# Spreading the pad stores and the late routing over the expert tiles, and moving a projection to another PSUM bank

### What is the reference?

```python
h  = x @ W.T + (x @ A[i].T) @ Bm[i].T * s[i]            # per sequence, adapter i
x  = x + attention(h)                                   # 16 heads, causal
t  = x @ W2[j] + b2[j]                                  # per sequence, j of 16
top_val, top_idx = top_k(t @ router.T + rbias, 4); w = softmax(top_val)
g, u = split(t @ gate_up[e] + be_gu[e]); g = min(g, 7); u = clip(u, -7, 7)
y_e = ((u + 1) * g * sigmoid(1.702 * g)) @ down[e] + be_d[e]
out = x + sum over the 4 experts of w_e * y_e
```

### What does the change do?

The listing leaves out unchanged lines and blank lines.

- The load of tiles 24 to 31 stores two pad tiles behind each load; before, eight were stored behind the load of tiles 8 to 15 and eight behind that of 16 to 23.
- The conditioned input of batch i+1 is written to `bank[1]`, a bank of the scores, and waits for the mask of group 1; the wait for x1 and v moves behind it, to the key projection.
- The second scatter from the end (batch 14) and the last one (batch 15) go between adds 4 to 7 and 11 to 14 of the tiles; before, the first stood ahead of all adds and the second between adds 9 to 12.
- Choice, ranks, gates and the late plan are cut into smaller pieces and set behind tiles 4 to 18 on VectorE; tiles 16 to 23 are unrolled too.
- The first plan's last pieces move from step 14 into step 15 of the batches; the order of the seam on TensorE, ScalarE and VectorE changes.

```diff
@@ -41,7 +41,7 @@
...
 PLAN_STEP = EARLY_B + 2
-STATIC = 2 * RING
+STATIC = 3 * RING
 PADROWS = 128
...
@@ -188,6 +188,7 @@
...
         M = bank[6:8]
+        HB = bank[1]
         GU = bank[0:2]
...
@@ -344,20 +345,28 @@
...
+            def load_one(k, u, block):
+                wait(sp, s_added[u % 2], k * (RING // 2 * 16) + (u // 2 - 3) * 16)
+                sp.dma_start(xg[u], x_tiles[bass.ds(block, 1)].rearrange("o p w -> (o p) w")).then_inc(s_loaded[u], 16)
+
             def load(k):
...
                     if not isinstance(k, int) or RING * k + u < NT:
-                        wait(sp, s_added[u % 2], k * (RING // 2 * 16) + (u // 2 - 3) * 16)
-                        sp.dma_start(xg[u], x_tiles[bass.ds(v[u], 1)].rearrange("o p w -> (o p) w")).then_inc(s_loaded[u], 16)
-
-            def pad_behind(lo, hi):
-
-                _, v = nc.values_load_multi_w_load_instructions(
-                    first_pad[0:1, lo:hi], engines=(mybir.EngineType.SP,), min_val=0, max_val=TCOLS * 128 - 128,
+                        load_one(k, u, v[u])
+
+            def load_and_pad(k):
+
+                v = planned(mybir.EngineType.SP, 1, k, 0, RING, TCOLS - 1)
+                sp.wait_ge(s_tinit, 16)
+                sp.wait_ge(s_first_pad, 1)
+                _, behind = nc.values_load_multi_w_load_instructions(
+                    first_pad[0:1, 0:E], engines=(mybir.EngineType.SP,), min_val=0, max_val=TCOLS * 128 - 128,
                     skip_runtime_bounds_check_because="a count is at most the rows kept for an expert less 128")
-                for i in range(hi - lo):
-                    sp.dma_start(x_sorted[bass.ds(v[i], 128)], a["pad_tile"]).then_inc(s_pads, 16)
+                for u in range(RING):
+                    load_one(k, u, v[u])
+                    for e in (2 * u, 2 * u + 1):
+                        sp.dma_start(x_sorted[bass.ds(behind[e], 128)], a["pad_tile"]).then_inc(s_pads, 16)
...
@@ -387,12 +396,8 @@
...
             load(1)
-            sp.wait_ge(s_tinit, 16)
-            sp.wait_ge(s_first_pad, 1)
-            pad_behind(0, E // 2)
             load(2)
-            pad_behind(E // 2, E)
-            load(3)
+            load_and_pad(3)
...
@@ -454,7 +459,8 @@
...
-            steps(pool, -1, B + 1, 3, B - 1, step)
+            steps(pool, -1, B, 3, B - 1, step)
+            residual(B - 1, (B - 1) % 2, B // 2 - 1)
...
@@ -468,14 +474,19 @@
...
-            for t in range(SCATTER_AT):
+            def scatter_between(b, first):
+                stand_alone(pool, (z["slotrow_done"], b + 1), (z["token_done"], b + 1), (z["gate_done"], b + 1))
+                for j in range(TOPK):
+                    scatter_one(b, b % 2, j)
+                    add(first + j)
+
+            for t in range(SCATTER_AT[0]):
                 add(t)
-
-            stand_alone(pool, (z["slotrow_done"], B), (z["token_done"], B), (z["gate_done"], B))
-            for j in range(TOPK):
-                scatter_one(B - 1, (B - 1) % 2, j)
-                add(SCATTER_AT + j)
-            for t in range(SCATTER_AT + TOPK, NT):
+            scatter_between(B - 2, SCATTER_AT[0])
+            for t in range(SCATTER_AT[0] + TOPK, SCATTER_AT[1]):
+                add(t)
+            scatter_between(B - 1, SCATTER_AT[1])
+            for t in range(SCATTER_AT[1] + TOPK, NT):
                 add(t)
...
@@ -569,11 +580,10 @@
...
                 wait(pe, s_wb[par], (half + par) * 16)
-                wait(pe, z["x1_done"], b - 1)
-                wait(pe, z["v_done"], b)
+                wait(pe, z["mask_done"], (b - 1) * G + 2)
                 for k in range(C):
                     for c in range(C):
-                        m = pe.matmul(M[1][:, k * S:(k + 1) * S], Wb[par][:, c, k * 128:(k + 1) * 128],
+                        m = pe.matmul(HB[:, k * S:(k + 1) * S], Wb[par][:, c, k * 128:(k + 1) * 128],
                                       xT[par][:, c, :], start=(c == 0), stop=(c == C - 1))
...
@@ -702,14 +712,6 @@
...
                     scores(i, 3)
-                if first_tiles(i):
-
-                    pe.wait_ge(s_plan, PLAN1_TILES)
-                    pe.wait_ge(z["oT_done"], i)
-                    for w in range(2):
-                        m = pe.matmul(M[0][0:1, w * (PLAN_AT + EARLY):(w + 1) * (PLAN_AT + EARLY)], tile_of[:, w:w + 1],
-                                      ident[:, 0:PLAN_AT + EARLY], start=True, stop=True)
-                    m.then_inc(s_planrow, 1)
                 if first:
...
@@ -717,6 +719,13 @@
...
                     t_wo(i - 1)
+                if first_tiles(i):
+
+                    pe.wait_ge(s_plan, PLAN1_TILES)
+                    for w in range(2):
+                        m = pe.matmul(M[0][0:1, w * (PLAN_AT + EARLY):(w + 1) * (PLAN_AT + EARLY)], tile_of[:, w:w + 1],
+                                      ident[:, 0:PLAN_AT + EARLY], start=True, stop=True)
+                    m.then_inc(s_planrow, 1)
                 if attn:
...
@@ -725,6 +734,8 @@
...
                 if tail:
+                    if first_tiles(i):
+                        pe.wait_ge(s_plan, PLAN1)
                     t_x1T(i - 1, q)
...
@@ -732,6 +743,8 @@
...
                     wait(pe, z["h_done"], i + 2)
+                    wait(pe, z["x1_done"], i)
+                    wait(pe, z["v_done"], i + 1)
                     p_qk(i + 1, WkT, "k_ready")
...
@@ -747,14 +760,14 @@
...
                 if tail:
+                    if first_tiles(i):
+                        early_experts.append(experts_of(mybir.EngineType.PE, 0))
                     t_x2T(i - 1, q)
...
                     xt(0, 0, 0, 0)
-                    pe.wait_ge(s_plan, PLAN1)
-                    early_experts.append(experts_of(mybir.EngineType.PE, 0))
                 if proj:
...
@@ -777,27 +790,24 @@
...
             xt(2, 0, 2, 0)
-            gate_up(1, 1, e(1))
+            gate_up_half(1, 1, e(1), 0)
             t_wo(B - 1)
+            gate_up_half(1, 1, e(1), 1).then_inc(f["gu_ready"], 1)
             xt(3, 1, 3, 0)
-            pe.wait_ge(z["evac_done"], B * G)
-            ht(0, 0)
             t_x1T(B - 1, 1)
...
             xt(4, 0, 4, 0)
-            ht(1, 1)
+            pe.wait_ge(z["evac_done"], B * G)
+            ht(0, 0)
             gate_up_half(3, 1, e(3), 0)
...
             t_lg(B - 1)
-            xt(5, 1, 5, 0)
-            ht(2, 0)
+            ht(1, 1)
             pe.wait_ge(z["lg_done"], B)
...
             pe.wait_ge(z["x1_done"], B)
-            down(1, 1, e(1))
-            gate_up(4, 0, e(4))
...
@@ -810,11 +820,11 @@
...
-            for u in range(5, RING):
-                tstep(u, u, 0, lambda back, u=u: e(u - back))
-            e = experts_of(mybir.EngineType.PE, 1)
-            for u in range(RING):
-                tstep(RING + u, u, 1, lambda back, u=u: e(u - back))
+            for t in range(4, STATIC):
+                u = t % RING
+                if u == 0:
+                    e = experts_of(mybir.EngineType.PE, t // RING)
+                tstep(t, u, t // RING, lambda back, u=u: e(u - back))
             pe.wait_ge(s_plan, PLAN2)
...
@@ -887,7 +897,7 @@
...
                 if proj:
-                    evac(two(hT), M[1][:, 0:C * S], "h_ready", "h_done", i + 1, "v_ready", i + 1)
+                    evac(two(hT), (M[1] if isinstance(i, int) and i == -1 else HB)[:, 0:C * S], "h_ready", "h_done", i + 1, "v_ready", i + 1)
                 if tail:
...
@@ -918,18 +928,18 @@
...
             act.activation(scratch[:], small[:, 0:1], ACT.Sigmoid)
+            xt_out(2, 0)
             sig(0, 0)
-            xt_out(2, 0)
+            xt_out(3, 1)
+            evac(two(x1T), M[0][:, 0:C * S], "x1T_ready", "x1T_done", B - 1, "x2_ready", B - 1)
             sig(1, 1)
-            xt_out(3, 1)
-            ht_out(0, 0)
-            evac(two(x1T), M[0][:, 0:C * S], "x1T_ready", "x1T_done", B - 1, "x2_ready", B - 1)
             sig(2, 0)
             xt_out(4, 0)
+            ht_out(0, 0)
+            evac(two(x2T), M[0][:, 0:C * S], "x2T_ready", "x2T_done", B - 1, "lg_ready", B - 1)
             ht_out(1, 1)
-            evac(two(x2T), M[0][:, 0:C * S], "x2T_ready", "x2T_done", B - 1, "lg_ready", B - 1)
+            xt_out(5, 1)
             sig(3, 1)
-            xt_out(5, 1)
             ht_out(2, 0)
...
@@ -1050,6 +1060,8 @@
...
                     .then_inc(z["dtop_done"], 1)
+
+            def choose_mask(b):
                 wait(dve, z["topi_done"], b + 1)
...
@@ -1098,6 +1110,8 @@
...
                 wait(dve, f["gu_ready"], t + 1)
+                if isinstance(t, int):
+                    wait(dve, f["hh_done"], t - 1)
                 g2 = gu[par][:].rearrange("p k d -> p (k d)")
...
@@ -1159,9 +1173,11 @@
...
-            def skipped(per_expert):
+            def skip(per_expert):
                 so_far()
                 then(dve.tensor_tensor(out=past[:], in0=past[:], in1=per_expert[:], op=ALU.mult))
+
+            def skipped():
                 so_far()
...
```

(108 more changed lines are left out.)

### What does the profiler show before the change?

One profiled execution on the slowest core, in us unless ns is written; L12 is line 12 of the kernel. 1 busy time (PEld: TensorE's weight loads), 2 busy tenths in 40 slices (PEclk: granted clock), 3 DMA queues, 4 the chain that ended last, 5 costly groups with the idle time before them and its releaser, 6 DMA issues. The chain is left out here.

```text
span 553.3 us, 11299 instructions
## 1 busy us (share of the span) xinstructions
PE 497.8 (90%) x2676; PEld 328.0 (59%) x2677; DVE 413.8 (75%) x1132; ACT 250.1 (45%) x820; POOL 260.4 (47%) x196
## 2 busy tenths in 40 slices
PE   8899999999999999997889889899999999999900
PEld 4566777777666677764555546566566666656500
DVE  3578777778788877788686848588888878788812
ACT  1466666676666666666433313233333333333200
POOL 0233665555555666642164735345555554555520
PEclk9899999999999999998999979899999999999965
DMA  6934645554566663239135646555556555554469
GB/s 205 365 132 162 189 155 169 177 178 170 182 197 202 202 193 115 84 111 338 44 70 97 146 101 114 120 92 85 88 88 96 82 96 85 92 96 82 58 162 322
DMA packets 54973, 79.42 MB, mean 144 GB/s; under 512 B 6402, under 2 KB 43666, under 8 KB 54674
## 3 DMA queue, kind: packets, MB, share of 16 engines
q1 hardware_dynamic: 40498, 59.80, 35.1%
q0 software_dynamic: 14448, 19.31, 20.0%
HBM read 49.29 MB, written 28.23 MB: 140 GB/s over the span
## 5 line engine op out<-in xcount | busy, mean ns | idle before, releaser
L643 PE MATMUL bank<-We,xT 128*128 x316 | 150.6, 599 | 0.0
L840 ACT ACTIVATE P<-P,nmax 128x128 f32<-128x128 f32 x256 | 92.1, 394 | 47.7 <-DVE nmax L971 41.4
L435 POOL TENSOR_TENSOR kM<-kT,small 128x1024 f32<-128x1024 f32 x32 | 60.0, 1896 | 113.5 <-ACT kT L853 100.3
L685 PE MATMUL bank<-We,PT 128*128 x316 | 83.8, 389 | 2.9 <-ACT PT L877 2.6
L440 POOL DMA_INDIRECT x_sorted<-x,slot_row x64 | 63.1, 985 | 39.4 <-DVE x L1096 22.5
L643 PEld LDWEIGHTS bank<-We,xT 128*128 128x128 f32 x316 | 54.7, 193 | 38.1 <-issue 38.0
L867 ACT ACTIVATE xT<-bank 128x256 f32<-128x256 f32 x79 | 30.3, 383 | 94.9 <-PE bank L636 94.8
L601 PE MATMUL bank<-kM,qT 128*128 128x512 f32 x128 | 66.0, 621 | 0.2 <-issue 0.2
L685 PEld LDWEIGHTS bank<-We,PT 128*128 128x128 f32 x316 | 55.1, 194 | 9.8 <-issue 5.4
L847 ACT ACTIVATE PT<-bank 128x512 f32<-128x512 f32 x64 | 37.9, 592 | 29.5 <-PE bank L608 28.7
L467 POOL DMA_INDIRECT out_rows<-WqT,kM x20 | 31.8, 1592 | 34.2 <-DVE WqT L1118 30.4
(11 more groups left out here) (149 smaller groups left out, 861.4 us busy)
## 6 DMA issues: line engine op xcount, KB each, us to landing
We<-in_experts SPq DMA_DIRECT2D x16, 768.0 KB, 5.6
kM<-x_sorted SPq DMA_DIRECT2D x70, 136.5 KB, 2.6
be<-in_expert_biases SPq DMA_DIRECT2D x16, 384.0 KB, 6.9
W<-in_W SPq DMA_DIRECT2D x16, 256.0 KB
x_sorted<-in_pad_tile SPq DMA_DIRECT2D x17, 136.5 KB, 5.8
more_rows<-xb SPq DMA_DIRECT2D x1, 2176.0 KB, 10.6
xT<-in_xT SPq DMA_DIRECT2D x16, 128.0 KB
xrow<-in_x SPq DMA_DIRECT2D x16, 128.0 KB
```

The costliest lines, as they stand in the source:

```text
L435: pool.tensor_tensor(out=kM[:, c], in0=kT[:, c, :].unsqueeze(1).broadcast_to([128, CH, S]), in1=kmask[:].unsqueeze(2).broadcast_to([128, C ...
L643: return pe.matmul(GU[par][:], xgT[par][:, c * 128:(c + 1) * 128], We[:, bass.ds(e * WE + c * 2 * D, 2 * D)], start=(c == 0), stop=(c == C ...
L685: m = pe.matmul(YB[par][:, 0:H], hhT[par][:, c * 128:(c + 1) * 128], We[:, bass.ds(e * WE + (C * 2 * D + c * H), H)], start=(c == 0), stop ...
L840: m = act.activation(P[:, g, n, :], P[:, g, n, :], ACT.Exp, bias=nmax[:, g, n:n + 1], accum_out=summed)
```

### How fast was the old version?

| | |
|---|---|
| time, median of 3 runs | 555.56 us (553.95 to 560.13) |
| profiled execution, time | 555.19 us |
| profiled execution, span | 553.3 us |
| mean granted TensorE clock (1 is 2.4 GHz) | 0.962 |
| TensorE (PE) busy | 497.8 us (90%) |
| VectorE (DVE) busy | 413.8 us (75%) |
| ScalarE (ACT) busy | 250.1 us (45%) |
| GpSimd (POOL) busy | 260.4 us (47%) |

### Did it help?

Run time went down by 2.8%.

| | before | after |
|---|---|---|
| time, median of 4 runs of each | 556.11 us (553.95 to 560.13) | 540.37 us (538.66 to 544.60) |
| ratio after to before | | 0.972, 95% interval 0.9641 to 0.9799 |
| span of the profiled execution | 553.3 us | 538.7 us |
| TensorE busy | 497.8 us (90%) | 490.2 us (91%) |
| mean granted TensorE clock | 0.962 | 0.971 |

The account below looks back on a forecast made before the run. The prediction took TensorE to bound the steady tile part, leaving only the seam and its aftermath to gain from. Pad stores 9, scatter 2 and bank 4 us, less about 1 for the plan, give 14 us: 541.5 us, range 536 to 549.

Parts of the forecast that it names:

- Pad stores: On SyncE's queue, loads behind two bursts of eight stores come late; of 10.5 us lost at TensorE, 9 us counted as gain.
- Lowered clock: TensorE's lowered clock costs about 2.4 us in 310 to 325 us and 1.6 us in 340 to 380 us.
- Scatter of batch 14 behind the first adds: At the seam, the first slot comes free earlier, taking most of a 2.36 us landing at 288.20 off the path: 2 us.
- New bank for the conditioned input: In the batch loop, the matmul group runs during TensorE's waits for x1, 4.7 us in total: 4 us gained.
- First plan a step later: The first plan ends a step later and may hold the first tile load: about 1 us lost.

### Why was the prediction right, and where it was not?

The forecast was 541.5 us with a range of 536 to 549, and the time was 540.37 us. The main cause of the gain is the one it named: two bursts of eight pad stores on SyncE's queue, which held up the next tile load, are dissolved into pairs. With that part alone the kernel went from 555.46 to 544.68 us; with the bursts put back into the changed kernel it took 552.87 us.

That the sum came out so near is luck in part. Of the 14 us forecast, the 4 us for the new bank did not come. In their place the stores gave 2.9 us and the scatter 0.8 us more than counted, by the starts of the tiles, and the 1 us set aside for the plan was not lost.

- **Pad stores, forecast 9 us.** The forecast found 10.5 us of standing still and lowered clock behind the two bursts and took off 1.5 us for new delay by the stores behind tiles 24 to 31. Measured: 10.8 us with the stores alone, and 11.9 us by the starts of the tiles. Of new delay there was hardly any: with the stores alone spread, one wait of 0.6 us for a load was left. The forecast took 0.52 us for a store and some 3.9 us for a tile; the stores leave 0.7 us apart, and the starts of the gate/up matmuls are 3.02 us apart. The pair of stores takes 1.26 to 1.71 us of queue, still well under a tile.
- **What in a burst does the harm.** The forecast left this open between issue and transfer. Bursts of the same number of stores with 8 KB each in place of 136.5 KB brought back 10.1 of the 10.8 us. So it is mainly the 5.7 us for which the eight stores occupy the queue ahead of the load. Their 1.1 MB count for less: the load behind the first burst landed in 3.16 us with the narrow stores and in 3.96 us with the full ones. Behind the second burst it landed 1.3 us sooner, but reading more pad addresses there sent it off 1.3 us later, so that part is not cleanly measured. Each store occupies the queue for about 0.7 us, and with the bursts put back into the changed kernel a store landed in 2.6 to 3.9 us. The Trainium skill, page "DMA: Bandwidth & Descriptors", section "Issuing engines are not separate DMA queues", calls the sequencer's time to initiate a DMA usually small relative to the DMA itself. The traces agree for one store; eight in a row ahead of an urgent load are another matter.
- **Lowered clock, forecast 4 us of the 10.5: right in kind, too small.** The granted clock of 0.84 from 310 to 325 us, after TensorE had stood still for 4.0 us, is 1.00 after the change. It came back to 0.85 together with the stall when the narrow bursts were added. But of the 11.9 us that the bursts cost by the starts of the tiles, TensorE stood still for 4.0 and 2.5 us; the other 5.4 us came behind the stalls, where the clock was at its lower level. The forecast left out the window from 325 to 340 us, where the clock was 0.93, about 1 us by its own reckoning.
- **Scatter of batch 14 behind the first adds, forecast 2 us.** Right. The first add starts at 279.17 instead of 284.23 us, and the stretch from tile 6 to tile 7, with the wait for the load of tile 8, shrinks from 5.81 to 3.03 us: 2.8 us. With the scatter and its routing pieces put back it was 5.6 us again. The whole time rose to 545.12 us, a difference that the intervals don't separate.
- **New bank for the conditioned input, forecast 4 us: this step failed.** TensorE's 4.7 us of waits for x1 (the attention output added to x) did vanish, but twelve batch steps take 183.89 us before, 183.95 us after, and 183.91 us with the old bank put back, 15.33 us each. The times alone would not have shown it: with the old bank put back the kernel took 543.07 us, at a ratio of 0.971 to the kernel before on its chip, as against 0.972, within intervals of 4 us to either side. The matmul group ran 0.70 us earlier in the step, while ScalarE copied its result out at the same place, 5.50 us into the step, since that copy stood behind the exponentials in ScalarE's order. The wait moved: TensorE now waited for PT, the transposed attention probabilities (6.0 us), and for the copy (3.1 us). With the copy alone moved ahead of two exponentials, the steps take 15.04 us and the kernel runs in 537.25 us. The Trainium skill, page "Perfetto Trace Analysis", section "Tensor Engine Instruction (MATMUL, LD_WEIGHTS)", says that ScalarE, VectorE and GpSimd are strict FIFO. The trace agrees: in the step looked at, the copy starts when the two exponentials ahead of it are done, 1.1 us after its matmuls.
- **First plan a step later, forecast 1 us lost.** The start of tile 0 did not move (263.94 and 263.95 us), as its load landed at 260.9 us in both. Yet batch 13's rank matmuls came 2.0 us earlier, 248.72 instead of 250.70 us, as the value projection no longer stood behind the router's pieces on VectorE. What was won there was lost to a 2.8 us wait for that load. The later plan has a part in it: SyncE's queue waited 2.6 us for the plan ahead of the load, 0.6 us in the kernel before. The load left at 254.34 us, 0.8 us earlier than before, and landed 6.5 us later instead of 5.7, in a stretch where the DMA engines are 0.91 busy. That the last expert loads, issued from 244 to 248 us, slow it is only argued; no run took them away, and none put the plan back.
- **Left out of the sum.** From tile 0 to 6 the changed kernel is 1.4 us faster, where a wait of 1.6 us for the GLU's output on VectorE is gone; that the new order of the seam does this is argued, no run put it back. From tile 16 to 22, where the plan's pieces now stand, it loses 1.3 us; the kernel with only the stores spread doesn't. They cancel.

### What carries over to other kernels?

Look at what stands ahead of an urgent load in the queue that issues it: stores that nobody waits for soon cost their issue time, here nearly the same with a seventeenth of the bytes, so put them behind loads, a few at a time, where the queue would wait anyway. Before counting a TensorE wait as gain, follow the result to its reader: if the reader is an in-order engine that comes to it later anyway, only that engine's order is worth changing. And take the period of a loop from the starts of one instruction in it, not from a count of records.

### What did the runs show of the hardware?

- A store of 128 rows by SyncE holds the queue for about 0.70 us from one to the next, with 64 bytes a row as with 1,092: 5.6 and 5.7 us for eight. The bytes did not set this time here; whether the number of rows does was not run.
- A stall of TensorE costs more than its length, and a longer one need not cost more on top. In the kernel before it stood for 4.0 us, to 320.9 us, at a granted clock of 1.00 up to 320 us; from 321 to 327 us it worked at 0.50, the lower level of 1.2 GHz. With the bursts put back into the changed kernel it stood for 7.0 us, to 317.4 us, and the clock was 0.50 already from 314 us, while it still stood, and 1.00 again from 321 us. So the shorter stall was followed by some 6 us of work at the lower clock, the longer by some 3.4 us: from tile 14 to 16 the first cost 7.6 us, 3.6 beyond the stall, the second 8.8 us, 1.8 beyond it. A gate/up group behind the first stall took 3.31 us instead of 1.88. First windows of the kernel before and two of its gate/up groups, ahead of the stall and behind it, then windows with the bursts put back (start and end, length, busy time and records of TensorE, weight loads, VectorE, ScalarE, GpSimd; clock, DMA share, GB/s):

```profile
317.00:320.00 3.00, 0.00 (x0) 0.00 (x0) 0.00 (x0) 0.00 (x0) 2.39 (x3) 1.00 1.00 199
...
321.00:327.00 6.00, 6.00 (x16) 3.49 (x17) 2.64 (x7) 1.07 (x3) 0.38 (x1) 0.50 0.32 86
...
315.04 1.88 PE L643 MATMUL bank<-We,xT 128*128 x4
...
324.22 3.31 PE L643 MATMUL bank<-We,xT 128*128 x4
```

```profile
314.00:317.00 3.00, 0.00 (x0) 0.00 (x0) 0.00 (x0) 0.00 (x0) 0.19 (x1) 0.50 1.03 146
...
321.00:325.00 4.00, 4.00 (x15) 2.21 (x15) 3.07 (x10) 1.07 (x3) 2.70 (x3) 1.00 0.38 64
```
